# Causal mask of a fused attention stage: an addition to the scores on TensorE in place of a product with the probabilities on GpSimd

## The diff under test

For a step on the diagonal the two score products leave their accumulation open, and two more products add `identity x t128` to the first 128 columns of each half, where `t128` is now -1e30 behind the diagonal and 0 elsewhere. The exponential then gives zeros there. GpSimd's products and their semaphore are gone; the values wait for the exponential in every step. GpSimd's load of `We0` keeps its own wait.

```diff
-    t128 = prs[:, 1024:1280]
+    t128 = prs[:, 1024:1152]
@@ scores
                         m = t.matmul(out[:, r * 512 + off:(r + 1) * 512],
                                      kh[r * 64:(r + 1) * 64, hb * T + p * 128:hb * T + (p + 1) * 128],
-                                     q[r * 64:(r + 1) * 64, off:QW], start=True, stop=True)
+                                     q[r * 64:(r + 1) * 64, off:QW], start=True, stop=not is_diag(u, p))
+                    if is_diag(u, p):
+                        for r in range(2):
+                            m = t.matmul(out[:, r * 512 + off:r * 512 + off + 128], identb[:, :], t128,
+                                         start=False, stop=True)
@@ values
-                if is_diag(u, p):
-                    t.wait_ge(mkd.sem, mkd[seq[i]])
-                else:
-                    t.wait_ge(exd.sem, exd[seq[i]])
+                t.wait_ge(exd.sem, exd[seq[i]])
@@ vector_program
-        v.tensor_scalar(t128[:, 0:128], iot, 0.0, None, ALU.is_ge)
-        v.tensor_scalar(t128[:, 128:256], iot, 0.0, None, ALU.is_ge)
+        v.tensor_scalar(t128, iot, 0.0, -1e30, ALU.is_lt, ALU.mult)
@@ gpsimd_program
-        for i, (u, p) in enumerate(secs["l"][1]):
-            if is_diag(u, p):
-                g.wait_ge(exd.sem, exd[(u, p)])
-                off = (p - 4 * u[2]) * 128
-                a = att[:, (i % 3) * 1024:(i % 3 + 1) * 1024]
-                a = a.rearrange("p (r q) -> p r q", r=2)[:, :, off:off + 128]
-                mkd.tell(g.tensor_tensor(a, a, t128.rearrange("p (r q) -> p r q", r=2), ALU.mult), (u, p))
-            if (u, p) == (("l", 6, 3), 15):
-                g.wait_ge(kmm.sem, kmm[("l", 7, 3)])
-                load("v", "We0", W["fWe"].ap()[0])
+        g.wait_ge(kmm.sem, kmm[("l", 7, 3)])
+        load("v", "We0", W["fWe"].ap()[0])
```

More of the change, by code:

```diff
@@ L300, in build_nc @@
     lmm = tally("row_sum")
-    mkd = tally("masked")
     lnd = tally("recip")
@@ L324, in build_nc @@
                 lmm.mark(it)
-            elif is_diag(*it):
-                mkd.mark(it)
         for i in range(2 if tag == "l" else 1):
```

## What the kernel has to compute

```python
xn = _layernorm(x, axis=-1)
s = _L0_attn_ref(xn, ...)       # causal attention, 16 heads of 64
g = _silu(_L0_ffn_ref(xn, ...)) # six attention nodes, 8 heads of 128, no mask
x = x + s * g

# in _L0_attn_ref, T = 2048, Dh = 64
att = jnp.einsum('bhtd,bhsd->bhts', q, k) * (1.0 / math.sqrt(Dh))
causal = jnp.tril(jnp.ones((T, T), dtype=bool))
att = jnp.where(causal[None, None], att, -jnp.inf)
att = jax.nn.softmax(att, axis=-1)
o = jnp.einsum('bhts,bhsd->bhtd', att, v)
```

## The kernel as it stood

| what | value |
|---|---|
| median of 3 runs | 4563.51 us (4563.39 to 4949.23) |
| profiled execution, its own time | 4561.83 us |
| its span, slowest core | 4560.3 us |
| TensorE (PE) busy | 4293.9 us, 94% |
| VectorE (DVE) busy | 2142.3 us, 47% |
| ScalarE (ACT) busy | 2565.5 us, 56% |
| GpSimd (POOL) busy | 205.1 us, 4% |
| mask products on GpSimd | 128, median 667 ns, from 123.7 to 578.4 us |
| first scores of the causal stage | 119.18 us |

### Its profile

How to read it: one execution, slowest core, us unless ns; L and a number is a source line. 1 busy time by engine, 2 the same in 40 slices (tenths; PEclk the granted TensorE clock), 3 DMA queues, 4 the chain that set the end, 5 groups by cost and what they waited for, 6 DMA issues and landing times.

```text
span 4560.3 us, 71140 instructions; the slowest of 8 cores (4542.0 to 4560.3 us)
## 1 busy us (share of the span) xinstructions
PE 4293.9 (94%) x19973; PEld 1837.4 (40%) x19973; DVE 2142.3 (47%) x4246; ACT 2565.5 (56%) x2614; POOL 205.1 (4%) x290
## 2 busy tenths in 40 slices
PE   7888899999999999999999999999999999999994
PEld 3222234444444444443443434444444444444432
DVE  4555541555414555334555235554245554255547
ACT  3677733677515678206777017676127784158875
POOL 1111200000000000000000000000000000000000
PEclk9899999999999999999999999999999999999997
DMA  6200144002161020443021360021240202300014
GB/s 141 32 1 1 19 79 59 14 15 43 40 93 30 14 47 6 111 58 48 14 46 23 93 89 20 15 43 22 59 76 15 44 17 59 86 6 6 6 33 157
DMA packets 190879, 202.87 MB, mean 44 GB/s; under 512 B 131910, under 2 KB 132086, under 8 KB 189944
## 3 DMA queue, kind: packets, MB, share of 16 engines
q0 software_dynamic: 45520, 91.24, 13.6%
q1 hardware_dynamic: 144768, 106.98, 8.8%
q10 hardware_dynamic: 232, 0.10, 0.0%
HBM read 234.98 MB, written 54.53 MB: 63 GB/s over the span
## 4 chain that ended last, share of the span: by engine, by line
PE 81%; DVE 6%; ACT 5%; issue 4%; DMA 2%; SPq 0%; POOL 0%; DVEq 0%; ACTq 0%; POOLq 0%
PE pt L557 13%; PE pt L632 13%; PE pt L672 12%; PE pt L533 10%; PE pt L476 8%; PE pt L484 7%; PE pt L685 6%; ACT att L943 5%; PE pt L777 3%; PE pt L564 2%; DVE stat L1235 2%; PE pt L660 2%; PE pt L626 1%; PE pt L733 1%; PE pt L726 1%
## 5 line engine op out<-in xcount | busy, mean ns | idle before, releaser
L943 ACT ACTIVATE att<-pt,negM,scal 128x1024 bf16<-128x1024 f32 x1536 | 1802.3, 1203 | 684.6 <-DVE negM L1131 330.1
L632 PE MATMUL pt<-qh,kh 128*128 128x512 bf16 x3072 | 913.8, 379 | 51.5 <-ACT att L943 39.2
L672 PE MATMUL pt<-att,slots 128*128 128x512 bf16 x3072 | 915.9, 379 | 14.5 <-issue 14.0
L1256 DVE TENSOR_TENSOR prs<-att 128x512 bf16<-128x512 bf16 x1536 | 643.2, 420 | 457.2 <-ACT att L943 435.0
L685 PE MATMUL pt<-prs,ones_sq 128*128 128x512 bf16 x1536 | 582.3, 379 | 0.7 <-ACT lnt L910 0.3
L476 PE MATMUL pt<-slots,wx 128*128 128x512 bf16 x1792 | 480.4, 384 | 6.5 <-DVE stat L1241 4.2
L632 PEld LDWEIGHTS pt<-qh,kh 128*128 128x128 bf16 x3072 | 285.9, 98 | 453.8 <-issue 156.2
L672 PEld LDWEIGHTS pt<-att,slots 128*128 128x128 bf16 x3072 | 299.3, 98 | 375.8 <-issue 25.4
L484 PE MATMUL pt<-slots,ksl 128*128 128x512 bf16 x1536 | 401.3, 379 | 11.2 <-DVE bnc L1333 5.7
L943 ACT ACTIVATE att<-pt,negM 128x1024 bf16<-128x1024 f32 (+1 forms) x320 | 298.2, 983 | 132.0 <-PE pt L626 132.0
L882 ACT ACTIVATE slots<-pt,beT 128x1024 bf16<-128x1024 f32 x56 | 62.3, 1113 | 506.3 <-PE pt L557 506.3
(11 more groups left out here) (169 smaller groups left out, 3384.2 us busy)
## 6 DMA issues: line engine op xcount, KB each, us to landing
slots<-n_sp SPq DMA_DIRECT2D x40, 512.0 KB, 14.5
wv<-fWe POOLq DMA_DIRECT2D x24, 512.0 KB, 18.9
wx<-fWq POOLq DMA_DIRECT2D x24, 512.0 KB, 12.2
wu<-fWv POOLq DMA_DIRECT2D x24, 512.0 KB, 15.8
wu<-fWo POOLq DMA_DIRECT2D x24, 512.0 KB, 11.7
n_sp<-slots SPq DMA_DIRECT2D x24, 512.0 KB, 2.6
wek_sp<-fWe POOLq DMA_DIRECT2D x5, 2048.0 KB, 31.9
wv<-fWk POOLq DMA_DIRECT2D x20, 512.0 KB, 10.5
```

The source lines that it names most:

```text
L632: m = t.matmul(out[:, r * 512:(r + 1) * 512], kh[:, hb * T + kc * 128:hb * T + (kc + 1) * 128], q, start=True, stop=True)
L672: m = t.matmul(pO[ui % 2], sl(Aof[tag], kc * 1024 + h * 128, 128), a[:, r * 512:(r + 1) * 512], start=(kc == 0), stop=(kc == 15))
L943: exd.tell(s.activation(a, src, AF.Exp, bias=negM[:, ui % 3:ui % 3 + 1], scale=sc), (u, p))
L1256: prd.tell(v.tensor_tensor(prs[:, (i % 3) * QW:(i % 3 + 1) * QW], a[:, 0:QW], a[:, QW:2 * QW], ALU.add), it)
```

## Forecast, written ahead of the run

TensorE was taken to set the pace in the causal stage. From 4563.5 us: 10 us of removed waits off, 20 us of added products on, 2 us of clock off, about 4571 us, range 4552 to 4590.

## On the chip

The edit hardly moved the run time (-0.17%).

The kernel after takes 4559.63 us (median of 23 runs), the kernel before 4564.67 us (median of 23). The ratio is 0.9983, 95% interval 0.9975 to 0.9991: some 4 to 11 us faster, in a kernel that was forecast 7.5 us slower (4571, range 4552 to 4590). The time lies in the range; the direction was missed.

What follows compares the result with a forecast made beforehand.

Steps and rivals of the forecast that it cites:

- within 2%: Whole kernel: time after the change within 2% of before, chance 0.98; faster or slower by over 2%, 0.01 each.
- The removed waits: Causal stage: TensorE no longer waits for GpSimd's mask product; about 10 us removed in sum.
- the late first mask: Start of causal stage: GpSimd comes late to its first mask; TensorE's one wait of 4.7 us, counted as removed.
- half of the other 10.5 us: Causal stage: 19 other mask waits, each hiding a release by the exponential or VectorE; 5 us counted as removed.
- the removed 15.2 us: Causal stage: all of TensorE's waits for GpSimd's mask product, 15.2 us, removed by the change.
- The price of the products: TensorE's queue, causal stage: 256 identity products of 128 columns at 0.087 us each add 22 us.
- Later exponentials: Causal stage: products between scores and exponential start it about 0.2 us later; adds some 4 us.
- the 36 waits for one: Causal stage: the 36 times TensorE already waits for ScalarE's exponential, where the later start adds some 4 us.
- Absorbed work: Causal stage: where TensorE idles for VectorE's copy or a late exponential, some 6 us of added work is absorbed.
- The clock: Start of causal stage: shorter idle may bring TensorE's clock back earlier, 2 us; the drop in each head stays.
- the strongest way to the other side: Start of each head: busier TensorE keeps its clock from dropping, 27 us given back over 8 heads; kernel about 4545 us.

## Review

### Why the prediction was right or wrong

The kernel became faster by 4 to 11 us (4564.67 to 4559.63 us, ratio 0.9983), and it had been forecast slower, at 4571 us. The range held the time and "within 2%" was right.

**Main cause.** The change traded GpSimd's mask products, which TensorE waited for, against 256 identity products in TensorE's own queue, and both went in the forecast direction; but the new products were far cheaper than forecast. With no mask of any kind the causal stage took 454.9 us instead of 466.1, so dropping GpSimd's masks is worth 11.2 us. The 256 identity products put back only 5.1 us, to 460.0 us. Nearly half of the worth of the dropped masks lies in three places. The first unit (head pair 0, first 512 queries; 10.12 to 7.49 us without a mask) and the first unit of the last head pair (7.82 to 6.59 us) are those where GpSimd had loads ahead of the masks in its queue, and in the last unit (24.48 to 22.95 us) TensorE idled 0.53 us for a mask twice. That is 5.4 of the 11.2 us.

**The removed waits: forecast 10 us, measured 11.2 us.** The sum was right, its parts less so. The forecast took 4.7 us, in full, for the wait for the late first mask, and half of the other 10.5 us. The late mask was rightly seen as a wait of its own: with the masks kept and only the load moved behind them, the first unit fell from 10.12 to 8.18 us. But that shows 1.9 us, and no mask at all 2.6 us, not 4.7. The forecast took the exponential behind it as done already; without any mask TensorE still idled 1.57 us at this place, by the trace until an exponential. All other places gave 8.6 us where 5 were forecast, among them a second late mask, behind 2.94 us of load issues, which was overlooked. That the two errors nearly cancel is luck. Other waits did take part of the removed 15.2 us back, as forecast: without any mask TensorE's idle time in the stage fell by 8.6 us, from 67.8 to 59.2 us.

**The price of the products: forecast 20 us, measured 5.1 us. This is the step that failed.** It took 11.1 us of busy time for 128 older products of the same shape as 0.087 us each, 22 us for 256. But busy time of a short group holds the tail of its last product, which the next group overlaps. The start times in the timeline of the kernel before tell the price:

```profile
62.26 0.62 PE L512 MATMUL pt<-identb,slots 128*128 128x128 bf16 x8
62.71 0.59 PE L533 MATMUL pt<-wu,slots 128*128 128x512 bf16 x2
```

The next group starts 0.45 us behind eight products: 0.056 us each, though the row says 0.62 us. Of the sixteen groups, thirteen are of this length, and the first three took 1.01 us each, which raised the average further. The Trainium skill, page "TensorE: Matmul & The Clock Gate", section "Wait — 56ns, not 53.3ns?", gives 55.6 ns from start to start for 128 columns at the full clock; the trace agrees. Two make the 0.11 us by which diagonal steps without a wait grew (0.86 to 0.97 us), and 128 such pairs 14 us, not 22. With 14 in the place of 22 the forecast's own sum gives 4563.5 - 10 + 12 - 2 = 4563.5 us: no change, closer, and still not faster.

**Later exponentials, 4 us: not borne out.** The forecast said that an exponential starts 0.2 us later and that the 36 waits for one add some 4 us (36 times 0.2 would be 7). TensorE's waits for exponentials did rise, from 17.3 us before to 20.6 us after, but they are 19.9 us with no mask at all: nearly all of the rise came with the removed mask waits. Adding 256 products changed them by +0.7 us there, by -2.5 us where GpSimd's masks were kept, and by -1.7 us for a second set.

**Absorbed work, 6 us: right in kind, and not all of it.** TensorE's idle time in the stage fell with the products from 59.2 us (no mask) to 53.5 us (the kernel after), by 9.8 us where the masks were kept, and by 3.5 us for a second set. Part of it is the gap for VectorE's context copy, 2.63 us in each head without the products and 2.31 us with them. The price in the stage was near 5 us each time that 256 products were added: 4.7 us beside GpSimd's masks, 5.1 us without, 5.3 us for a second set.

**The clock: forecast 2 us, and named as the strongest way to the other side, at 4545 us.** That way was real, but small. The clock still fell in nearly every head, as forecast; yet the added products shorten the time at the lower level of 1.2 GHz: 74.2 us without a mask, 61.8 us with them, 50.9 us with twice as many. That such time matters was shown by filling TensorE's wait for VectorE's context copy with 112 products of zeros: the time at the lower level fell to 27.9 us, the stage to 453.2 us and the kernel to 4548.22 us. At the 0.20 us of stage for each us at the lower level that this gives, the change's own 16.4 us less (78.2 to 61.8) are an estimated 3 us; at the 0.42 us that cores of one kernel show among themselves, 7 us. The forecast's 27 us for this way had counted every fall as gone, and the lost clock at full worth.

So the products' missing 9 us (14 against 5.1) are 5.7 us of idle time that they filled and an estimated 2.5 to 5 us of clock, from 12.4 us less at the lower level than without a mask. The two together fit, but with the 0.20 us the same working gives 1.7 us beside GpSimd's masks, where 4.7 was measured, and 8.3 us for a second set, where 5.3 was. The split between them is not settled. The Trainium skill, page "TensorE: Matmul & The Clock Gate", section "Terms", puts the penalty at half of the time throttled to 4 of 8 clock pulses. Here 33.9 us less gave 6.8 us, a fifth: TensorE also waits in such a stretch (1.06 us for an exponential in one of 6.8 us), and the measurement decides.

### What to carry to other kernels

Take the price of a small matmul from the distance between starts in the timeline, not from busy time divided by the count: in short groups the tail of the last one is in it, which the next instruction overlaps. A mask on an engine that also issues loads costs most where its queue holds a load ahead of it; look for those few places before pricing the average wait. Where a trace shows that TensorE's clock falls behind a gap, ask what the gap costs later as well: work put into it can be better than free. When a wait is removed, look at what releases the engine next: here other waits took back nearly half of it.

### What the runs showed of the hardware that was not expected

- 112 products of zeros, 1.7 us in each of seven gaps of about 2.3 us, made the kernel after faster: its stage became 6.8 us shorter, and the kernel took 4548.22 us against 4561.97 us for the kernel before on the same chip. Such products one unit later, 128 of them and with TensorE busy, made the stage 11.3 us longer.
- Cores of one execution of the same program differ in the time at the lower clock level, 55.1 to 68.6 us in the kernel after, and their stages with it, 457.1 to 462.6 us. A difference of a few us between two programs can be such a shift.
- Two products with the same identity and 128 columns take 0.11 us between two other matmuls, although each of their weight loads is recorded with 98 ns: the loads overlap.
